# The last MLP of a two-layer network: its output bias added to the residual by GpSimd, its transposes reading the residual in place, its chunks written out

## The edit

In the last stage the matmul with the row of ones goes. `b2` is loaded to all 128 partitions with a broadcast DMA of its own semaphore, and GpSimd adds it to `X`, four tiles per chunk, as soon as that chunk's transposes are done; VectorE waits for that (`x_sum`) before it adds the down result to the tile. The copy to `hn` goes: the transposes read `X` itself. The first transposes are issued ahead of the preparation of `b1`, and the wait for the weights comes last. In `chunks`, which all three MLP stages share, the loop goes: the 8 chunks are written out one after the other on TensorE, ScalarE and VectorE.

```diff
-            b2 = sb(tag + "_b2", [1, nb, D], F32)
-            ones_row = sb(tag + "_ones", [1, P], F32)
+            b2 = sb(tag + "_b2", [P if gelu else 1, nb, D], F32)
+            if expert:
+                ones_row = sb(tag + "_ones", [1, P], F32)
...
         def chunks(eng, body):
 
-            for u in range(2):
-                body(u, 0, u, u == 0, False)
-            with eng.Fori(1, NC // 2 - 1) as it:
-                for u in range(2):
-                    body(2 * it + u, it, u, False, False)
-            for u in range(2):
-                body(NC - 2 + u, NC // 2 - 1, u, False, u == 1)
+            for c in range(NC):
+                body(c, c // 2, c % 2, c == 0, c == NC - 1)
...
-                    sp.dma_start(b2[:, 0, :], a["L1_ffn_b2"].rearrange("(one d) -> one d", one=1))\
-                        .then_inc(b_in, 16)
+                    sp.dma_start(b2[:, 0, :], a["L1_ffn_b2"].rearrange("(one d) -> one d", one=1)
+                                 .broadcast_to([P, D])).then_inc(b2_in, 16)
...
             def _(pool):
-                if not swiglu:
+                if gelu:
+                    pool.wait_ge(b2_in, 16)
+                    with pool.Fori(0, NC) as c:
+                        pool.wait_ge(hnT, KD * c + KD)
+                        for j in range(TPC):
+                            pool.tensor_tensor(X[:, TPC * c + j, :], X[:, TPC * c + j, :],
+                                               b2[:, 0, :], ALU.add).then_inc(x_sum, 1)
+                if expert:
                     pool.memset(ones_row[:, :], 1.0).then_inc(ones_set, 1)
...
                 transposed(0, 0)
+                if gelu:
+                    act.wait_ge(b_T, 2)
                 chunks(act, body)
...
                     for j in range(TPC):
                         tile = TPC * c + j
-                        if swiglu:
-                            ins = normalised(dve, k, hn[:, u, j, :], tile)
-                        else:
-                            ins = dve.tensor_scalar(hn[:, u, j, :], X[:, tile, :], 1.0, None,
-                                                    ALU.mult)
-                        ins.then_inc(hn_ready, 1)
+                        normalised(dve, k, hn[:, u, j, :], tile).then_inc(hn_ready, 1)
...
-                        if f == 3 and not last and not expert:
+                        if f == 3 and not last and swiglu:
                             rows(c + 1, 1 - u)
...
                         else:
+                            dve.wait_ge(x_sum, TPC * c + j + 1)
                             ins = dve.tensor_tensor(X[:, tile, :], src, X[:, tile, :], ALU.add)
...
                 pe.sem_inc(down, 8)
-                if not swiglu:
-                    pe.wait_ge(b_in, 16 * (4 if expert else 2))
-                    pe.wait_ge(ones_set, 1)
+                def small():
+                    pe.wait_ge(b_in, 16 * (4 if expert else 1))
+                    if expert:
+                        pe.wait_ge(ones_set, 1)
                     pe.transpose(PS[:, 7, 0:nb * NF], b1r[:, :], k.ident[0:nb * NF, 0:nb * NF])\
                         .then_inc(b_T, 1)
                     pe.wait_ge(b_T, 2)
-                if not expert:
-                    pe.wait_ge(w_in, 16 * (3 if swiglu else 2))
+
+                if expert:
+                    small()
...
+                            src = X[:, TPC * c + j, :] if gelu else hn[:, u, j, :]
                             mm = pe.transpose(PS[:, 4 + kd, P * j:P * j + P],
-                                              hn[:, u, j, P * kd:P * kd + P], k.ident[:, :])
+                                              src[:, P * kd:P * kd + P], k.ident[:, :])
...
-                                           start=(f == 0), stop=(f == NF - 1 and swiglu))
-                        if not swiglu:
+                                           start=(f == 0), stop=(f == NF - 1 and not expert))
+                        if expert:
                             mm = pe.matmul(dst, ones_row[:, :], b2[:, c if expert else 0, :],
                                            start=False, stop=True)
                         mm.then_inc(down, 1)
 
                 transpose(0, 0, 0)
+                if gelu:
+                    small()
+                if not expert:
+                    pe.wait_ge(w_in, 16 * (3 if swiglu else 2))
                 chunks(pe, body)
```

More of the change, by code:

```diff
@@ L1631, in stage_mlp @@
             b1 = sb(tag + "_b1", [P, nb * NF], F32)
-            b2 = sb(tag + "_b2", [1, nb, D], F32)
-            ones_row = sb(tag + "_ones", [1, P], F32)
+            b2 = sb(tag + "_b2", [P if gelu else 1, nb, D], F32)
+            if expert:
+                ones_row = sb(tag + "_ones", [1, P], F32)
         if not gelu:
             gb = sb(tag + "_gb", [P, 2, KD], F32)
-        hn = sb(tag + "_hn", [P, 2, TPC, D], F32)
+        if not gelu:
+            hn = sb(tag + "_hn", [P, 2, TPC, D], F32)
         hT = sb(tag + "_hT", [P, 2, KD, CH], F32)
@@ L1640, in stage_mlp @@
         io = sb(tag + "_io", [P, 2, TPC, D], F32)
-        (w_in, b_in, b_T, ones_set, hn_ready, hnT, hT_ready, up, silu, G_ready, down, x_sum, x_out,
+        (w_in, b_in, b2_in, b_T, ones_set, hn_ready, hnT, hT_ready, up, silu, G_ready, down, x_sum, x_out,
          var_ready, std_ready, renorm, freed, combined, stat) = k.sems(
-            tag, "w_in b_in b_T ones hn_ready hnT hT_ready up silu G_ready down x_sum x_out "
+            tag, "w_in b_in b2_in b_T ones hn_ready hnT hT_ready up silu G_ready down x_sum x_out "
             "var std renorm freed combined stat")
@@ L1862, in renormalise @@
                         dve.wait_ge(renorm, TPC * c + TPC)
-                if not expert:
+                if swiglu:
                     rows(0, 0)
@@ L1905, in transpose @@
                         pe.wait_ge(rows_in[u], 16 * it + 16)
-                    else:
+                    elif swiglu:
                         pe.wait_ge(hn_ready, TPC * c + TPC)
```

## The computation

```python
def _L1_ffn_ref(x, w1, b1, w2, b2):
    h = jax.nn.gelu(jnp.einsum('bse,eh->bsh', x, w1) + b1, approximate=False)
    return jnp.einsum('bsh,he->bse', h, w2) + b2
...
x = _layernorm(x + _L1_ffn_ref(x, L1_ffn_w1, L1_ffn_b1, L1_ffn_w2, L1_ffn_b2), axis=-1)
return x
```

## Baseline

| | |
|---|---|
| runs | 4354.43, 4360.22, 4363.12; median 4360.22 |
| the profiled execution, its own time | 4360.39 |
| its span, first to last instruction | 4358.7 |
| mean granted TensorE clock | 0.905 of full speed |
| PE busy | 3492.9 (80% of the span) |
| DVE, ACT, POOL busy | 2423.3 (56%), 1683.0 (39%), 1125.9 (26%) |
| DMA, mean | 53 GB/s |
| the SwiGLU stage's matmuls | from 2364.8 to 2714.4 |
| the expert stage's matmuls | from 3032.6 to 3292.6 |
| the last stage | from 4080.6 (its first DMA issue) to the end |

### One profiled run, no edit

How to read it: one execution, slowest core, us unless ns; L and a number is a source line. 1 busy time by engine, 2 the same in 40 slices (tenths; PEclk the granted TensorE clock), 3 DMA queues, 4 the chain that set the end, 5 groups by cost and what they waited for, 6 DMA issues and landing times. The chain is left out here.

```text
span 4358.7 us, 47735 instructions
## 1 busy us (share of the span) xinstructions
PE 3492.9 (80%) x16943; PEld 1763.7 (40%) x16943; DVE 2423.3 (56%) x4118; ACT 1683.0 (39%) x2694; POOL 1125.9 (26%) x967
## 2 busy tenths in 40 slices
PE   6889989876589999998997998412992688778799
PEld 2333444333233333333332655301661355456465
DVE  2999999999277676676771233672003133344212
ACT  4655555553135555455554121200220234333322
POOL 3766677765220012210000000002003422211000
PEclk9999999999799999999998999555996888889899
DMA  2222222221411211211201000002222655653100
GB/s 77 71 68 68 60 75 71 68 66 53 75 40 21 36 29 36 42 33 28 33 9 45 15 10 5 1 0 87 87 92 58 122 100 108 105 92 60 30 20 20
DMA packets 205940, 230.84 MB, mean 53 GB/s; under 512 B 57912, under 2 KB 155529, under 8 KB 204413
## 3 DMA queue, kind: packets, MB, share of 16 engines
q1 hardware_dynamic: 201502, 215.45, 21.6%
q0 software_dynamic: 4224, 12.59, 0.9%
HBM read 182.07 MB, written 45.88 MB: 52 GB/s over the span
## 5 line engine op out<-in xcount | busy, mean ns | idle before, releaser
L1363 DVE TENSOR_REDUCE g_mxp<-PS 128x1 f32<-128x512 f32 (+3 forms) x1280 | 723.0, 606 | 219.3 <-PE PS L1509 119.6
L1235 ACT ACTIVATE g_pT<-PS 128x1024 f32<-128x1024 f32 (+3 forms) x640 | 552.7, 894 | 476.2 <-PE PS L1524 282.4
L377 POOL TENSOR_TENSOR WB<-m_dtx,WB 128x1024 f32<-128x1024 f32 x256 | 601.6, 2354 | 297.0 <-DVE WB L521 269.7
L409 ACT ACTIVATE PS<-m_dt,m_A 128x512 f32<-128x512 f32 x512 | 353.3, 691 | 437.0 <-DVE WB L512 436.5
L1501 PE MATMUL PS<-g_KT,WB 96*128 96x512 bf16 (+3 forms) x1280 | 425.8, 360 | 105.9 <-DVE g_mxp L1363 93.0
L606 PE MATMUL PS<-WB,ident 128*128 128x512 f32 x1024 | 503.7, 615 | 0.0
L512 DVE TENSOR_TENSOR_SCAN WB<-PS,m_state,WB 128x512 f32<-128x512 f32 x384 | 471.1, 1269 | 14.9 <-ACT PS L409 14.8
L1524 PE MATMUL PS<-WB,g_KT 99*128 99x512 bf16 (+3 forms) x1280 | 358.2, 352 | 1.2 <-ACT g_pT L1235 0.6
L521 DVE TENSOR_TENSOR WB<-WB,PS 128x1024 f32<-128x1024 f32 x256 | 307.8, 1202 | 9.9 <-PE PS L592 4.2
L1501 PEld LDWEIGHTS PS<-g_KT,WB 96*128 96x128 bf16 x1280 | 116.4, 98 | 479.3 <-DVE g_mxp L1363 399.8
L1543 PE MATMUL PS<-g_pT,WA 128*32 128x512 f32 (+3 forms) x2560 | 301.9, 544 | 0.6 <-ACT g_pT L1235 0.6
(11 more groups left out here) (294 smaller groups left out, 5380.0 us busy)
## 6 DMA issues: line engine op xcount, KB each, us to landing
WB<-b_rows SPq DMA_DIRECT2D x256, 256.0 KB, 3.1
WB<-in_L_ffn_w SPq DMA_DIRECT2D x18, 1024.0 KB, 8.6
WB<-g_dq SPq DMA_DIRECT2D x96, 128.0 KB, 4.0
WB<-w_dq SPq DMA_DIRECT2D x96, 128.0 KB, 7.4
w_KT<-w_dk SPq DMA_DIRECT2D x96, 128.0 KB, 7.9
g_rden<-g_dn SPq DMA_DIRECT2D x128, 64.0 KB, 2.0
w_dv<-WA SPq DMA_DIRECT2D x8, 1024.0 KB, 5.6
w_V<-w_dv SPq DMA_DIRECT2D x16, 512.0 KB, 11.4
```

Source lines behind the costliest of these rows:

```text
L377: pool.tensor_tensor(hh[:, g % RING, :, :], dtx[:, MB * h:MB * h + MB, :], Bs[:, g % BRING, :].unsqueeze(1) .broadcast_to([P, MB, CH]), AL ...
L409: act.activation(PS[:, 2 + b, :], dt[:, c % 2, m, :], ACT.Exp, scale=Aneg[:, n, m:m + 1]).then_inc(dA_ready, 1)
L1235: act.activation(pT[:, n % 2, 2 * pair:2 * pair + 2, 0:width], PS[:, 2 * pair:2 * pair + 2, at:at + width], ACT.Exp, scale=DH ** -0.5).the ...
L1363: dve.tensor_reduce(mxp[:, q % 6, i % QB, hh:hh + per, k0 // CH if causal else 0], PS[:, 4 + m % 2, :].rearrange("p (h n) -> p h n", h=per ...
```

## Measured

Change in run time: -0.6%.

The changed kernel takes 4331.53 (median of 5 runs, 4325.27 to 4334.69) against 4360.22 before (median of 5): 28.7 less, ratio 0.994, 95% interval 0.9924 to 0.9956. The difference is small, 0.6%, but the interval excludes none at all. The forecast was 4331.1. The execution that was profiled is the fastest of the five, 4325.27, with a span of 4323.6.

A forecast was written before the change was run, and what follows sets the result against it. TensorE was taken to bound the last stage, SwiGLU and the experts. Bias matmuls 25.4, start 2.6 and loop 1.3 sum to 29.3, taking 4360.39 to 4331.1; range 4323 to 4342.

The forecast's parts named there:

- The bias matmuls: Last stage: removing 64 one-row matmuls, a pair per tile, saves 3.18 a chunk, 25.4 in all; lower bound 19.8.
- The argument by SwiGLU's down phase: SwiGLU's same down matmuls without bias take 13.92 to the next up, the last stage's 17.10: 0.80 a tile.
- the 0.62 that the chain shows: Rival for the last stage's down phase: a bias pair costs only 0.62, 19.8 in all, kernel 4336.7; chance 0.08.
- The rival at 0.435: Last stage: a bias pair costs only the pace of two down instructions, 13.9 in all, kernel 4342.6; chance 0.02.
- The adds on GpSimd: Last stage: adds of 0.724 each, 2.9 a chunk, hidden behind TensorE, with 13 of cover in chunk 0; cost nothing.
- The start: Last stage's start: up begins 3.5 earlier, the half clock takes part back; net gain 2.6, between 1.4 and 3.9.
- The middle of 2.8 and 7.9: Last stage's start: the clock rises 2.8 to 7.9 after up begins, so 2.7 is lost to half speed.
- The loop: Chunks 2 to 5 of three MLP stages: written out, they save 0.08, 0.17 and 0.08 each, 1.3 in all.
- The tail: After the last down matmul: add, statistics, norm and store stay as they are, 0.

The follow-up runs named there:

- full-depth run: Changed kernel with the bias back on TensorE as a matmul of 128 rows of 1/128, no GpSimd adds; 4340.71, ratio 0.9958 to the kernel before.
- runs with 32 and 64 rows: Changed kernel with the bias back on TensorE as matmuls of 32 or 64 rows; last-stage chunk 31.88, and 31.88 or 31.89; no kernel time given.
- the loops back: Changed kernel with the loop over chunks 2 to 5 put back in SwiGLU and the experts, last stage left written out; 4332.88, one run.
- the one with one row: Changed kernel with the bias back on TensorE as a one-row matmul, no GpSimd adds; 4351.35, ratio 0.9981 to the kernel before.
- dummies: 12 unread identity transposes at each MLP stage's start, added to the kernel with experts' bias on VectorE and loads in order of use; 4292.54 and 4293.20.

## Looking back

### Why the prediction was right, point by point

- **The bias matmuls**, forecast 25.4, measured 26.1: the first to the last down matmul got 26.4 shorter, less 0.3 for the loop in this stage. The argument by SwiGLU's down phase was right, and the choice against the 0.62 that the chain shows was worth 6. The forecast took its two marks at the ends of the down phase and took 25.4 for the most that the term could be. Between those marks it was exact (17.10 before, 13.92 now, in every chunk), but the last bias matmul also slowed the next up: from an up phase's first matmul to the first down matmul it is 14.78 before and 14.68 now, and seven such phases make the 0.7 by which the measured term lies above the forecast's own upper bound. The full-depth run shows the cause, a change of depth in the stream; the runs with 32 and 64 rows show that its size doesn't matter. The rival at 0.435 is what a pair at full depth costs; one row doesn't get it.
- **The adds on GpSimd**, forecast at nothing: nothing. No wait of TensorE or VectorE names GpSimd, and the first four adds ended at about 4085.9, 18 ahead of the first down result. Moving them to VectorE changes nothing.
- **The start**, forecast 2.6 (1.4 to 3.9), measured 28.80 - 26.49 = 2.3. Up came 3.54 earlier, forecast 3.5. The clock took back 1.23, forecast 0.9: in the changed kernel the granted clock was 0.50 until about 4088.9 (0.53 in the row below), 6.1 after up began, where I had taken 5.4. In the seven other profiles of the same start the first up phase took between 16.06 and 16.97, and the gain against the one profile before comes to 2.1 to 3.1, inside the stated range. The middle of 2.8 and 7.9 was a guess between two rows, and that it came near is luck in part.

```profile
4088.00:4089.00 1.00, 1.00 (x3) 0.38 (x2) 0.00 (x0) 0.67 (x1) 0.00 (x0) 0.53 0.00 0
```

- **The loop**, forecast 1.3, measured 0.9 in SwiGLU and the experts and 0.3 in the last stage. No wait for code showed up, in either form: the size was right, the reason given for it was not (see the loops back).
- **The tail**, forecast 0, measured 0.
- **What the forecast overlooked.** The wait for the weights moved in SwiGLU too. There the transposes now stand 10 ahead of up, but up came only 0.8 earlier after the stage's first DMA issue (13.5 for 14.3): it waits for ScalarE's copy, and that for `s_gb`, whose DMAs stand behind the weights in SyncE's queue (ScalarE began at 2364.89, released by `s_gb`). At the first down matmul 0.5 was left in the two profiles, and the experts' start, with unchanged code, was 0.4 longer; both are within what these starts vary by. And Gelu's table load, which ran beside the first up matmuls before, came after the first up block (4086.68 for 1.28), behind ScalarE's new wait for `b1`. It makes TensorE wait 0.3 to 0.4 once in the runs where the clock rose early, such as the one with one row; in the profiled execution of the changed kernel TensorE didn't wait for it.

The terms as measured add up to 26.1 + 2.3 + 1.2 + 0.5 - 0.4 = 29.7, and the medians differ by 28.7. The gap of 1.0 is within what the interval leaves open (19 to 33). The mechanisms were right but for the loop's, and so were the sizes within 1; that the forecast and the median agree to 0.4 is luck, since five runs of the changed kernel alone spread over 9.

### What to carry to other kernels

An instruction's price on a saturated engine is what the stream takes with it minus what the stream takes without it, and another stage that runs the same stream without it is the place to read that. Measure from one phase to the same phase a round later, so that what the instruction does to its neighbours is in it; the chain's own figure was a quarter too low here. A bias, or any other accumulating matmul of small depth between full ones, is worth moving to an engine that touches the result anyway. If it has to stay on TensorE, padding it to the full 128 rows halved its cost. At a stage's start, issue loads in the order of first use and give each its own semaphore: this won about 13.7 by the trace, together with an early table load, where reordering the work behind the loads had won 2 to 4.

### What the runs showed of the hardware that was not expected

- In this float32 stream a weight tile of 1, 32 or 64 rows between full ones leaves 0.33 of idle time before its load, and the full one behind it as much; the three depths cost the same, 0.82 a pair. With 128 rows the pair costs nothing but the pace, 0.216 an instruction. The gap is also paid by the up phase that follows.
- The half clock at a stage's start depends on what TensorE did just before. In the last stage 1.9 of transposes and 2.8 of dummies ran up to 0.7 before the first up matmul; the granted clock went from 0.50 to 1.00 at about 4053.7, and up ran at full speed from its start (first up phase 13.97, 15.5 and 17.0 without the dummies). In SwiGLU, where TensorE stood idle for 4.0 between the transposes behind the dummies and up, they gained nothing: 30.5 and 32.1 from the first up matmul to the first down matmul, 32.0 and 30.6 without.
